# A Newton step on VectorE from mean, spread and a constant 1/count, with GpSimd making the low half

**Profile.** The page is one execution under the profiler, slowest core; times in us unless marked ns, Lnnn a source line. Parts: engine busy times, 40 slices in busy tenths (PEclk is TensorE's granted clock), DMA queues, the critical chain, the costliest instruction groups (busy, mean ns, idle before and its releaser), DMA issues. The chain is left out here.

```text
span 5285.5 us, 97828 instructions
## 1 busy us (share of the span) xinstructions
PE 4246.7 (80%) x34164; PEld 3163.3 (60%) x34164; DVE 3097.2 (59%) x10467; ACT 2936.3 (56%) x6423; POOL 355.5 (7%) x457
## 2 busy tenths in 40 slices
PE   6878777777777788753809999999699999988998
PEld 4555555555555555553708787888455555566775
DVE  5777777787787777840036666665344444444444
ACT  5776677777777776721305555555355555553222
POOL 0000000000000000014151111111000000000000
PEclk9888899999999988956959999999899999997999
DMA  0000000000000000101210000000000000000001
GB/s 14 10 10 9 9 8 7 9 9 9 9 9 9 9 9 6 47 6 62 75 45 13 15 12 15 12 15 13 6 5 4 4 5 4 4 4 16 0 0 32
DMA packets 131991, 74.27 MB, mean 14 GB/s; under 512 B 55520, under 2 KB 125920, under 8 KB 131808
## 3 DMA queue, kind: packets, MB, share of 16 engines
q1 hardware_dynamic: 125792, 58.70, 4.3%
q0 software_dynamic: 6016, 13.64, 0.9%
HBM read 25.93 MB, written 18.87 MB: 8 GB/s over the span
## 5 line engine op out<-in xcount | busy, mean ns | idle before, releaser
L568 ACT ACTIVATE s_root<-s_dist,ones 128x1024 f32<-128x1024 f32 x720 | 797.5, 1113 | 544.5 <-PE s_dist L490 541.1
L639 DVE BATCH_NORM_STATS2 s_st<-s_w 128x6 f32<-128x512 f32 (+7 forms) x2048 | 791.6, 446 | 333.0 <-ACT s_w L575 330.2
L490 PE MATMUL s_dist<-s_step_hi,ident_h 128*128 128x512 f16 (+7 forms) x2048 | 380.7, 306 | 491.6 <-DVE s_step_hi L655 491.2
L575 ACT ACTIVATE s_w<-s_root 128x512 f32<-128x512 f32 x1152 | 661.8, 621 | 18.3
L1467 ACT ACTIVATE mla_att<-mla_scores,mla_peak 128x128 f32<-128x128 f32 (+1 forms) x1024 | 340.4, 429 | 476.3 <-DVE mla_peak L1539 476.3
L490 PEld LDWEIGHTS s_dist<-s_step_hi,ident_h 128*128 128x128 f16 x2048 | 159.5, 104 | 631.7 <-DVE s_step_hi L655 591.6
L1539 DVE TENSOR_REDUCE mla_peak<-mla_scores 128x4 f32<-128x1024 f32 (+1 forms) x192 | 234.8, 1223 | 492.2 <-PE mla_scores L1420 492.2
L2186 PE MATMUL mla_scores<-mla_kM,mla_qT 128*128 128x512 f32 x768 | 384.2, 623 | 13.1 <-DMA mla_kM<-mla_kT 13.1
L1898 ACT ACTIVATE gqa_att<-gqa_scores,gqa_peak 128x256 f32<-128x256 f32 (+7 forms) x1024 | 375.3, 405 | 21.7 <-DVE gqa_peak L1977 21.7
L1907 ACT ACTIVATE gqa_attT<-gqa_scores 128x512 f32<-128x512 f32 (+1 forms) x320 | 160.2, 552 | 399.7 <-PE gqa_scores L1864 399.7
L490 PE MATMUL s_dist<-s_step_lo,ident_h 128*128 128x512 f16 (+7 forms) x2048 | 375.7, 303 | 0.0
(11 more groups left out here) (245 smaller groups left out, 7896.8 us busy)
## 6 DMA issues: line engine op xcount, KB each, us to landing
s_qM<-s_qT SPq DMA_DIRECT2D x512, 8.0 KB
mla_kM<-mla_kT SPq DMA_DIRECT2D x512, 8.0 KB
gqa_vX<-gqa_vX SPq DMA_DIRECT2D x64, 96.0 KB, 2.1
slots<-s_slot_zeros SPq DMA_DIRECT2D x8, 640.0 KB, 6.1
s_rows<-slots SPq DMA_DIRECT2D x40, 128.0 KB, 2.1
done<-s_res POOLq DMA_DIRECT2D x40, 128.0 KB, 2.2
s_xin<-in_L_attn_x SPq DMA_DIRECT2D x32, 128.0 KB, 2.2
s_xres<-in_L_attn_x SPq DMA_DIRECT2D x32, 128.0 KB, 2.1
```

Of the source, the lines that this page charges most:

```text
L490: last = pe.matmul(interleaved(dist[s], mu)[:, at:at + keys, :], identity[:, :], broadcast_middle(values[:, unit:unit + 2], keys), start=F ...
L568: act.activation(root[s][:, :], dist[s][:, :], ACT.Abs_reciprocal_sqrt, bias=c["ones"][:, 0:1])\
L575: act.activation(w[s][:, part], root[s][:, part], ACT.Square).then_inc(w_ready[s], 1)
L639: last = dve.bn_stats(st[s][:, unit:unit + 2, :].rearrange("p h c -> p (h c)"), w[s][:, at:at + 2 * keys_of(b)])
```

**Timings so far.**

| | us |
|---|---|
| profiled execution, own time / span | 5287.05 / 5285.5 |
| stretch inside the first stage, 100 to 2080 | 1980.00 |
| in it busy: VectorE / TensorE matmul / ScalarE / GpSimd | 1541.52 / 1514.77 / 1435.66 / 0.00 |
| in it TensorE waited for `step_hi` (340 times) | 424.0 |
| in it ScalarE waited for `dist` from TensorE (351 times) | 457.4 |
| granted TensorE clock in it, share of full speed | 0.94 |

**Reference program.**

```python
s = jnp.einsum('bhnd,bhmd->bhnm', Q, K) * scale
lam = s_masked.max(-1) + 1.0
for _ in range(4):
    d = jnp.maximum(lam[..., None] - s, EPS)
    w = jnp.where(mask, 1 / d, 0.0)                 # q = 1
    f = w.sum(-1) - 1.0
    fp = -jnp.where(mask, 1 / d ** 2, 0.0).sum(-1)
    lam = lam - f / fp
p = w / w.sum(-1); out = p @ V
```

**Change tried.** The step was made from count, mean and spread: sum = count * mean, then sum * mean, then + spread, the reciprocal, and (sum - 1) times it, all on VectorE, each waiting for the one before; the step was made once in f32 and once in f16, and VectorE subtracted the two for the low half. Now numerator and denominator are both divided by count, with 1/count from a constant table. VectorE makes the square of the mean, the scaled spread and the excess without waits between them, then their sum, the reciprocal, and the f16 high half. GpSimd runs the same loop, multiplies excess and reciprocal in f32 for itself, and subtracts the high half for the low half.

```diff
-    NEWTON_STEPS = 5
+    NEWTON_STEPS = 4
...
+            def remainder(use, s, chunk, phase):
+
+                units = units_of(chunk)
+                pool.wait_ge(dve_step[s], use * CHUNK_STEPS + NEWTON_STEPS * phase)
+                pool.tensor_tensor(step_at[s][:, 0:units], excess[s][:, 0:units], inv[s][:, 0:units], ALU.mult)\
+                    .then_inc(step_ready[s], 1)
+                pool.wait_ge(step_ready[s], use * NEWTON + phase)
+                pool.wait_ge(hi_ready[s], use * NEWTON + phase)
+                pool.tensor_tensor(step_lo[s][:, 0:units], step_at[s][:, 0:units], step_hi[s][:, 0:units],
+                                   ALU.subtract).then_inc(lo_ready[s], 1)
...
-                count, mean, spread = (st[s][:, 0:units, f] for f in range(3))
+                mean, spread = (st[s][:, 0:units, f] for f in (1, 2))
+                one_over_count = per_key[:, chunk, 0:units]
                 settle(s, use, at + 1, moments(use, s, chunk, phase))
-                settle(s, use, at + 2, dve.tensor_tensor(sumw[s][:, 0:units], count, mean, ALU.mult))
-                settle(s, use, at + 3, dve.tensor_tensor(smm[s][:, 0:units], sumw[s][:, 0:units], mean, ALU.mult))
-                settle(s, use, at + 4, dve.tensor_tensor(sumw2[s][:, 0:units], smm[s][:, 0:units], spread, ALU.add))
-                settle(s, use, at + 5, dve.reciprocal(inv[s][:, 0:units], sumw2[s][:, 0:units]))
-                dve.scalar_tensor_tensor(step_at[s][:, 0:units], sumw[s][:, 0:units], -1.0, inv[s][:, 0:units],
-                                         ALU.add, ALU.mult)
-                dve.scalar_tensor_tensor(step_hi[s][:, 0:units], sumw[s][:, 0:units], -1.0, inv[s][:, 0:units],
-                                         ALU.add, ALU.mult).then_inc(hi_ready[s], 1)
-                dve.wait_ge(hi_ready[s], use * NEWTON + phase)
-                dve.tensor_tensor(step_lo[s][:, 0:units], step_at[s][:, 0:units], step_hi[s][:, 0:units],
-                                  ALU.subtract).then_inc(lo_ready[s], 1)
+                dve.tensor_tensor(square[s][:, 0:units], mean, mean, ALU.mult)
+                dve.tensor_tensor(variance[s][:, 0:units], spread, one_over_count, ALU.mult)
+                settle(s, use, at + 2, dve.tensor_tensor(excess[s][:, 0:units], mean, one_over_count, ALU.subtract))
+                settle(s, use, at + 3, dve.tensor_tensor(second[s][:, 0:units], square[s][:, 0:units],
+                                                         variance[s][:, 0:units], ALU.add))
+                settle(s, use, at + 4, dve.reciprocal(inv[s][:, 0:units], second[s][:, 0:units]))
+                dve.tensor_tensor(step_hi[s][:, 0:units], excess[s][:, 0:units], inv[s][:, 0:units], ALU.mult)\
+                    .then_inc(hi_ready[s], 1)
```

More of the change, by code:

```diff
@@ L178, in stage1 @@
     st = [sb(f"st{s}", [P, 8, 3]) for s in range(SLOTS)]
-    sumw = [sb(f"sumw{s}", [P, 8]) for s in range(SLOTS)]
-    smm = [sb(f"smm{s}", [P, 8]) for s in range(SLOTS)]
-    sumw2 = [sb(f"sumw2{s}", [P, 8]) for s in range(SLOTS)]
+    excess = [sb(f"excess{s}", [P, 8]) for s in range(SLOTS)]
+    square = [sb(f"square{s}", [P, 8]) for s in range(SLOTS)]
+    variance = [sb(f"variance{s}", [P, 8]) for s in range(SLOTS)]
+    second = [sb(f"second{s}", [P, 8]) for s in range(SLOTS)]
+    per_key = sb("per_key", [P, len(ROWS_OF), 8])
     inv = [sb(f"inv{s}", [P, 8]) for s in range(SLOTS)]
@@ L226, in stage1 @@
     dve_step = each_slot("dve_step")
+    step_ready = each_slot("step_ready")
     heads_made = sem("heads_made")
@@ L313, in _, with body @@
             pool.memset(vX[1][:, :, :, :], 0.0).then_inc(zeroed, 1)
+            def remainder(use, s, chunk, phase):
[7 more added lines that the diff above has]
+                                   ALU.subtract).then_inc(lo_ready[s], 1)
+            def body(i, first=False, last=False, tail=False):
+                for step in steps(tail):
+                    for s, use, pair, at, u, chunk, phase in active(i, step, first, tail):
+                        if 1 <= phase <= NEWTON:
+                            remainder(use, s, chunk, phase)
+            bodies(pool, body)
         @block.sync
@@ L722, in _ @@
                 dve.memset(own_head[rows, g:g + 1], 1.0)
+            for chunk in range(len(ROWS_OF)):
+                for r, b in enumerate(ROWS_OF[chunk]):
+                    dve.memset(per_key[:, chunk, 4 * r:4 * r + 4], 1.0 / keys_of(b))
             for u in range(2):
```

**Outcome.** Change in run time: -1.6%.

The changed kernel takes 5213.57 us (median of 4 runs, 5204.91 to 5225.76) against 5307.36 us for the kernel before in the same comparison (4 runs), so 94 us less by the medians. The ratio, which is not formed from these two medians, is 0.9841 with a 95% interval of 0.9805 to 0.9877: 65 to 103 us less. The profiled executions are 5287.05 us before and 5225.76 us after, only 61 us apart: the one before had a mean granted clock of 0.925, where 25 other runs of the same kernel average 0.916.

A forecast was written before the change was run, and what follows sets the result against it. The first stage was taken as a ring through ScalarE, VectorE and TensorE, VectorE fullest. Gains of 0.12 or 0.43 us, about half of 336 steps each, gave about 90 us, less a little: 5220 us, between 5150 and 5285.

The forecast's parts named there:

- VectorE's freedom: First stage: VectorE is free for the next slot's moments after about 0.90 us instead of 1.21, 0.31 us less.
- The split of the sum: First stage: steps where only the ring counts gain 0.12 us, those where two slots queue on VectorE 0.43 us.
- an earlier high half: Newton phase: the high half ends 0.97 us after the first small operation instead of 1.09, 0.12 us less.
- with about half of the 336 steps each: First stage: half the steps gain 0.12 us, half 0.43: 0.27 us x 336, about 90 us.
- VectorE's waits for w: First stage: VectorE idles for ScalarE's w in only 176 of about 320 steps; in the others moments queue.
- the queue: On VectorE, the next slot's moments wait behind the previous slot's small operations; such a step gains 0.43 us.
- The formula's own term: VectorE's new chain: three overlapped operations (0.38 us), sum (0.20), reciprocal (0.23), high half (0.16): 0.97 us.
- GpSimd's price: Low half on GpSimd: about 0.20 us per 8-element operation; two with hand-overs end about 0.55 us after the reciprocal.
- its slack: Low half on GpSimd: done 0.55 us after the reciprocal, needed by TensorE only at 0.87 us, so hidden.
- The feared 0.61 us per operation: Rival: GpSimd as dear at 8 elements as at 256, about 5435 us; chance 0.07 for slower by over 1%.

**Why the prediction was right, and which of its terms were not.**

**The main cause.** The gain comes from taking two small operations, the f32 step and the subtraction that makes the low half, off VectorE, which serves all three slots in a fixed order. With the old formula kept and only these two on GpSimd the kernel took 5247.0 us against 5308.3 before, 61 of the 94 us; with the new formula kept and both back on VectorE it took 5320.3 us, no gain (ratio 1.0012, interval 0.9988 to 1.0037). Putting one operation per phase back on VectorE behind the finished high half, where it holds VectorE for some 0.20 us and delays nothing else of that phase, made the changed kernel 67 us slower, 5280.9 us (56 us by the ratios).

**The time came out as forecast** (5220 us forecast, 5213.6 measured), and VectorE's freedom does count, as the prediction held. The durations were right to 0.01 us: the high half was expected 0.97 us after the first small operation and came at 0.96; VectorE was to be free after 0.90 us and was after 0.89.

**The split of the sum was wrong.** The prediction let half of the steps gain only by an earlier high half and half by that and VectorE's freedom together. By this, 0.20 us more of VectorE behind the high half should cost 34 us, and the same operation ahead of it 101 us. They cost 67 and 94 us. So occupancy was priced at about half of its worth. The mere delay of the high half cost 5307.2 - 5280.9 = 26 us and was priced at 67, over twice its worth. The term that was mis-sized is "with about half of the 336 steps each": 67 us is what 0.20 us would cost in all 336 steps. It rested on VectorE's waits for w, 176 in some 320 steps, read as steps in which VectorE's time is free. They are not: 67 us of the 576 x 0.20 = 115 us that were added over the 576 Newton phases came through, more than half, although VectorE had sat waiting for w for 273 us of a stretch of 1980 us in the kernel before. How the queue builds up step by step was not traced.

**The formula's own term was wrong.** With fewer dependent operations, but all of them on VectorE, the high half came 0.05 us earlier (1.04 us after the first small operation against 1.09) and VectorE's next work 0.06 us (1.15 against 1.21). By the prediction's sum 0.05 us is worth 25 us; alone the formula was worth nothing: 12 us slower by the medians, within an interval that leaves at most 6 us of gain. On top of the move it seems to count (5247.0 to 5213.6 us), but the intervals of the two ratios overlap (0.9836 to 0.9896 and 0.9805 to 0.9877), and why it should count only there was not settled.

**The number owes something to luck.** At the measured rates, 67 us for 0.20 us of VectorE's time and 26 us for 0.20 us of a later high half, the forecast's own 0.31 and 0.12 us would be worth some 104 + 16 = 120 us, an estimate from these runs; 94 came. Occupancy priced too low, the high half priced too high and a formula that gave nothing by itself offset each other in the sum.

**GpSimd's price was read right, its slack was not.** Two wide operations of the kernel before (1044 ns at 512 elements, 614 at 256) extrapolated to 0.20 us at 8 elements, and it took 201 to 202 ns. The feared 0.61 us per operation did not occur. The prediction let TensorE need the low half only after the matmuls of the high half, 0.87 us after the reciprocal. In the trace of the changed kernel these matmuls ran until 1010.32 us, but the weight load of the low half began at 1010.12, and the low half was ready at 1010.00: hidden, by 0.12 us and not by 0.32. With one more GpSimd operation in that path, 0.27 us, the weight loads waited for the low half for 107 us of a stretch of 1900 us instead of 21, and the kernel lost an estimated 33 us (at equal granted clock; 50 us by the ratios).

**What two rules of the Trainium skill make of it.** "VectorE: DVE Perf Modes", in "Rules for kernel authors", says to minimise the number of operations, not of semaphores. The outcome agrees: eight operations with fewer waits in place of seven gave nothing (5320.3 us against 5308.3), two operations fewer gave 61 us. In "The DRAIN you can't avoid" the page also finds, for eight copies in a row, that a semaphore after each costs nothing extra; this trace differs for operations of 8 elements, where independent ones without a wait start 0.08 us apart and dependent ones with a wait about 0.20 us, and the measurement decides. "GPSIMD Engine Reference", in "Engine selection", sends elementwise work to VectorE because GpSimd is about 2 times slower with two inputs. Here GpSimd took 0.20 us for what VectorE does in 0.17, and the move paid all the same, since GpSimd was idle and its result mostly came before it was needed (TensorE's weight loads waited for it for 21 us of 1900).

**What to carry to other kernels.**

In this kernel an engine that serves several pipelined slots in a fixed order was priced by how long each visit holds it, even while the profile showed it idle in other places. So what such an engine does after the result that the others wait for is the first thing to try on an idle engine. Before moving it, find when the result is needed (here the weight load of the low half, 0.20 us before the high half's matmuls end) and add up the new engine's operations and hand-overs to that point. Shortening a dependent chain on the same engine without taking operations away should be measured alone before it is credited.

**What the runs showed of the hardware.**

The granted clock moves these times as much as a small change does, and it is not the same for two kernels or two chips. In one trace the four matmuls of the high half over 320 elements took 1.04 us at 1000.82 and 0.61 us at 1008.40. The windows of the kernel before (us; busy us and count of TensorE, its weight loads, VectorE, ScalarE and GpSimd; then granted clock, DMA share, GB/s) show 0.58 around the first, and long stretches of the stage at 0.85 and at 0.99; 1.00 is the upper level of 2.4 GHz, and a mean in between mixes it with the lower one of 1.2 GHz.

```profile
1000.50:1002.80 2.30, 1.98 (x10) 1.50 (x11) 2.13 (x12) 1.12 (x3) 0.00 (x0) 0.58 0.00 0
```

```profile
400.00:600.00 200.00, 160.94 (x1025) 117.40 (x1023) 146.56 (x596) 138.17 (x198) 0.00 (x0) 0.85 0.04 9
...
800.00:1000.00 200.00, 147.40 (x1086) 108.28 (x1084) 159.71 (x646) 150.35 (x215) 0.00 (x0) 0.99 0.03 7
```

VectorE gets through 646 operations in 200 us at 0.99 and 596 at 0.85, 8% fewer. Over the whole first stage the profiled execution before had 0.93 and that of the changed kernel 0.90:

```profile
160.00:2290.00 2130.00, 1627.94 (x11234) 1195.58 (x11233) 1644.36 (x6670) 1530.94 (x2188) 0.00 (x0) 0.93 0.05 11
```

```profile
160.00:2230.00 2070.00, 1652.80 (x11219) 1223.89 (x11218) 1505.48 (x6110) 1518.32 (x2184) 219.07 (x1086) 0.90 0.05 11
```

Set beside the kernel before at the changed kernel's own mean clock of 0.914 (5318 us, by 25 us for each 0.010 of clock, fitted to 25 runs of the kernel before), the changed kernel is 103 us faster on average, where 94 were timed: by this estimate some 9 us went back through the clock. On another chip the kernel before ran at a mean clock of 0.927, and a variant with the new formula, in which GpSimd makes only the subtraction, ran at 0.909 there: the 56 us that it gains at equal clock, by the same estimate, vanished in the timing (ratio 0.9991, interval 0.9967 to 1.0016).

The runs don't show why the clock is lower, and it can settle together with the kernel's own rhythm. In the trace of the kernel before, six pairs of sequences in a row took 136.5 to 136.6 us each at 0.99; in that of the new formula with everything on VectorE, six in a row took 143.3 to 143.4 us each at 0.92. A time at equal clock is therefore an estimate, and not one that the kernel need ever reach.
